# A two-layer pre-activation convolution: three engine loops turned by one stage, one activation table, and row loads put in another order

### What is the reference?

```python
# x: (16, 64, 224, 224) float32
def _gn(v, G=32, eps=1e-5):
    B_, C_, H_, W_ = v.shape
    g = v.reshape(B_, G, C_ // G, H_, W_)
    m = jnp.mean(g, axis=(2, 3, 4), keepdims=True)
    s = jnp.var(g, axis=(2, 3, 4), keepdims=True)
    return ((g - m) / jnp.sqrt(s + eps)).reshape(v.shape)

# layer 0: 3x3 convolution of 64 channels, with masks on the weight's two channel axes
x = x + masked_conv(_gn(x), weight, bias, channel_mask, input_channel_mask)
# layer 1: of the normed x, the first 16 channels go through a 1x31 and a 31x1 depthwise filter;
#          then a 1x1 convolution over all 64 channels, and an exact gelu
def _L1_conv_ref(x, w_1xk, b_1xk, w_kx1, b_kx1, w1, b1):
    x1, x2 = (x[:, :16], x[:, 16:])
    x1 = _dwconv(x1, w_1xk, b_1xk, [(0, 0), (15, 15)])
    x1 = _dwconv(x1, w_kx1, b_kx1, [(15, 15), (0, 0)])
    out = jnp.concatenate((x1, x2), axis=1)
    out = jnp.einsum('bchw,oc->bohw', out, w1[:, :, 0, 0]) + b1[None, :, None, None]
    return jax.nn.gelu(out, approximate=False)
x = x + _L1_conv_ref(_gn(x), ...)
```

### Which lines change?

TensorE, VectorE and ScalarE get a loop whose body is `phase(n)`, `between(n + 1)`, with `between(0)` in front of it and 13 turns instead of 14; SyncE and GpSimd keep the loop as it was. ScalarE begins every `between` with a gelu of one column into a scratch column, and the copy out of PSUM is an Identity activation instead of a copy. On SyncE, the statistics loads of chunks 16 and 17 go ahead of the wait for the stored planes, only 3 chunks of filtered rows are loaded at the end of `between`, and chunks 3 and 4 follow behind the first two restores in `phase`.

```diff
+        GATE, GATE2, WARM = 30, 31, 32
...
+        def images_turned(eng, phase, between):
+
+            phase(-1, False, True, True)
+            between(0, True, True)
+            with eng.Fori(0, NI - 3) as n:
+                phase(n, True, True, True)
+                between(n + 1, True, True)
+            phase(NI - 3, True, True, True)
+            between(NI - 2, True, False)
+            phase(NI - 2, True, True, False)
+            between(NI - 1, False, False)
+            phase(NI - 1, True, False, False)
...
# SyncE, phase
                 if mix:
                     for j in range(2):
                         restore(n, j)
+                        load_d(j + 3)
...
# SyncE, end of between
-                for u in range(4):
-                    sp.wait_ge(d_out[u], 1 + (n + 1) * 16 * QS)
-                for j in range(5):
-                    load_d(j)
                 if stats:
                     for k in range(SB, SB + 2):
                         load_stats(sp, n + 2, k, (0,))
+                for u in range(4):
+                    sp.wait_ge(d_out[u], 1 + (n + 1) * 16 * QS)
+                for j in range(3):
+                    load_d(j)
...
# ScalarE
             def between(n, conv, stats):
+                nc.scalar.activation(col(WARM), col(PW), ACT.Gelu)
...
-                    nc.scalar.copy(flat(pa[:, c % 4]), ps[0:HH, 4 + c % 2, 0:N]).then_inc(pa_done, 1)
+                    nc.scalar.activation(flat(pa[:, c % 4]), ps[0:HH, 4 + c % 2, 0:N], ACT.Identity).then_inc(pa_done, 1)
...
-            images(act, phase, between)
+            images_turned(act, phase, between)
...
-            images(pe, phase, between)
+            images_turned(pe, phase, between)
...
-            images(dve, phase, between)
+            images_turned(dve, phase, between)
```

More of the change, by code:

```diff
@@ L99, in conv_preact_kernel @@
         (MU, DM, SQ, VE, R0, NT), (MU2, DM2, SQ2, VE2, R02, NT2) = range(18, 24), range(24, 30)
-        GATE, GATE2 = 30, 31
+        GATE, GATE2, WARM = 30, 31, 32
         dt_, zt = work[0:HH], planes[0:HH]
```

### What did one profiled run look like?

How to read it: one execution, slowest core, us unless ns; L and a number is a source line. 1 busy time by engine, 2 the same in 40 slices (tenths; PEclk the granted TensorE clock), 3 DMA queues, 4 the chain that set the end, 5 groups by cost and what they waited for, 6 DMA issues and landing times.

```text
span 4003.7 us, 151857 instructions
## 1 busy us (share of the span) xinstructions
PE 3392.0 (85%) x60162; PEld 2480.8 (62%) x60162; DVE 2864.5 (72%) x4489; ACT 2189.9 (55%) x2845; POOL 883.3 (22%) x484
## 2 busy tenths in 40 slices
PE   1897969889798897969889798897979979799994
PEld 1675657657576565756657576565766656577670
DVE  5667858678586876858678586886858778585763
ACT  1335646466464655646556464655636556465655
POOL 0221313123131321303123031221303213131310
PEclk9998989999899998989989899898989999899995
DMA  9958788787888879888787888878888798886767
GB/s 218 226 130 239 222 223 247 204 252 215 224 242 228 240 215 243 226 216 245 212 243 217 222 241 222 241 212 231 239 220 239 212 250 223 223 248 192 206 173 199
DMA packets 422870, 892.68 MB, mean 223 GB/s; under 512 B 89412, under 2 KB 213444, under 8 KB 422084
## 3 DMA queue, kind: packets, MB, share of 16 engines
q1 hardware_dynamic: 256644, 532.41, 50.3%
q10 hardware_dynamic: 165440, 349.67, 30.8%
HBM read 569.77 MB, written 311.95 MB: 220 GB/s over the span
## 4 chain that ended last, share of the span: by engine, by line
PE 48%; DMA 20%; SPq 14%; issue 8%; DVE 5%; ACT 3%; ACTq 1%; POOL 0%; DVEq 0%; POOLq 0%
PE ps L586 36%; PE ps L614 7%; DMA planes<-s_x_split 5%; DMA s_dw_out<-work 5%; DMA x<-s_x_split 5%; SPq L240 3%; DMA gt<-in_x 3%; SPq L231 3%; PE ps L687 2%; PE ps L689 2%; SPq L225 2%; DMA x<-s_dw_out 2%; SPq L205 2%; SPq L216 2%; SPq L211 1%
## 5 line engine op out<-in xcount | busy, mean ns | idle before, releaser
L586 PE MATMUL ps<-zh,wt 64*64 64x448 f16 (+1 forms) x34560 | 1871.4, 344 | 46.5 <-DVE x L853 22.5
L586 PEld LDWEIGHTS ps<-zh,wt 64*64 64x64 f16 x34560 | 1220.2, 109 | 584.6 <-issue 265.6
L383 POOL TENSOR_TENSOR zl<-z,zh 128x896 f16<-128x896 f32 x448 | 866.2, 1933 | 2760.0 <-ACT z L417 2740.2
L586 PE MATMUL ps<-zl,wt 64*64 64x448 f16 (+1 forms) x17280 | 1087.9, 340 | 4.3 <-issue 4.3
L414 ACT ACTIVATE zh<-xt,v 128x896 f16<-128x896 f32 x448 | 509.3, 1137 | 464.9 <-PE ps L586 198.0
L586 PEld LDWEIGHTS ps<-zl,wt 64*64 64x64 f16 x17280 | 640.2, 108 | 193.1 <-issue 17.9
L614 PE MATMUL ps<-x,w1n 64*64 64x448 f32 x3584 | 491.6, 611 | 280.0 <-DMA x<-s_dw_out 161.9
L853 DVE SCALAR_TENSOR_TENSOR x<-ps,v,xt 64x448 f32<-64x448 f32 x896 | 612.2, 683 | 13.4
L842 DVE SCALAR_TENSOR_TENSOR gt<-gt,v,x 128x896 f32<-128x896 f32 x224 | 314.4, 1404 | 318.0 <-DMA x<-s_x_split 317.6
L861 DVE BATCH_NORM_STATS2 st<-x 128x6 f32<-128x448 f32 x896 | 516.5, 618 | 15.5
L417 ACT ACTIVATE z<-xt,v 128x896 f32<-128x896 f32 x448 | 501.6, 1120 | 0.0
(11 more groups left out here) (96 smaller groups left out, 2093.4 us busy)
## 6 DMA issues: line engine op xcount, KB each, us to landing
xt<-in_x SPq DMA_DIRECT2D x454, 224.0 KB, 4.1
xt<-in_x ACTq DMA_DIRECT2D x442, 224.0 KB, 4.2
xs<-in_x SPq DMA_DIRECT2D x244, 224.0 KB, 5.1
planes<-s_x_split SPq DMA_DIRECT2D x256, 196.0 KB, 5.8
s_dw_out<-work ACTq DMA_DIRECT2D x256, 196.0 KB, 5.4
x<-s_dw_out SPq DMA_DIRECT2D x896, 56.0 KB, 3.2
x<-s_x_split SPq DMA_DIRECT2D x896, 56.0 KB, 3.4
out_y<-gt SPq DMA_DIRECT2D x224, 224.0 KB
```

What stands on the lines that cost most here:

```text
L383: nc.gpsimd.tensor_tensor(zl[:, ring(c), 1:W + 1], z32[:, c % 2], zh[:, ring(c), 1:W + 1], ALU.subtract).then_inc(zl_done, 1)
L586: ins = nc.tensor.matmul(ps[tile_of(h, g), conv_bank(c) + g, e * W:(e + nr) * W], wt[halves[h], hl, 3 * ky + kx, :], zz[halves[h], row:row ...
```

### What were the times without the change?

| | us |
|---|---|
| time before, median of 3 runs (3984.33 to 4000.13) | 3985.02 |
| profiled execution, its own time | 4005.54 |
| its span | 4003.7 |
| PE busy (85% of the span) | 3392.0 |
| DVE busy (72%) | 2864.5 |
| ACT busy (55%) | 2189.9 |
| POOL busy (22%) | 883.3 |

### Did it help?

The edit hardly moved the run time (+0.37%).

The changed kernel is slower: 4008.55 us (median, 3993.99 to 4020.35) against 3993.02 us for the kernel before in the same series of runs (3977.66 to 4010.90). The ratio is 1.0037, with a 95% interval of 1.0024 to 1.0049, so about 0.0037 x 3993 = 15 us were lost, a little over 1 us in each turn of the image loop. 3977 us had been forecast.

What follows compares the result with a forecast made beforehand. The prediction took the waits for SyncE's planes and the first filtered rows as the bounds. From 3985 us, 18 us gained by the table load less about 10 for later rows gave 3977 us, range 3952 to 3997.

Steps and rivals of the forecast that it cites:

- the gain that did not come: Whole image loop, 14 turns: 18 us from the table load less about 10 for later rows, so 8 us gained.
- at their new place the turns should be hidden: Start of `phase`: the turned loops cost nothing, as TensorE idles 9.57 us until the first filtered rows land.
- the old place: Start of `between`, where the loop came round: turning counted as nothing, since ScalarE waits for planes from SyncE, whose loop stays.
- The forecast of 18 us from the table load: Start of `phase`: the gelu's 1.28 us table load between first and next mixed chunk goes in 14 turns, 18 us gained.
- The 0.5 to 1.0 us per image by which the rows were to land later: Start of `phase`: two statistics loads move ahead of the filtered rows' loads, costing 7 to 14 us over 14 images.
- loading three chunks of rows instead of five should free nothing: Start of `phase`: no gain, since the first restore needs the first mixed chunk, which ends just before the restore anyway.
- 18 us less 10: Sum over 14 turns: 18 us gained from the table load, less about 10 for later rows, 8 us gained.
- the forecast's strongest way to the other side: Loop's new head: table load stays right before the first gelu, rows land 1.5 us later per image, giving 4006 us.

### Why was the prediction wrong?

The main cause of the loss of 15 us is that the loops of TensorE, VectorE and ScalarE were turned. With those three loops put back, and the new order and the single table kept, the kernel took 1.0003 (0.9989 to 1.0018) of the time before; with them turned it takes 1.0037 (1.0024 to 1.0049). Turning the three loops in the kernel before, with nothing else, gave 1.0042 (1.0026 to 1.0059). Of the 31.5 us between the forecast of 3977 us and the 4008.55 us measured, 8 us are the starting value (3985.02 us, the median of three runs, where 19 runs gave 3993.02), 8 us the gain that did not come, and 15.5 us the loss.

The step that failed: "at their new place the turns should be hidden", because TensorE idles 9.57 us there until the first filtered rows land. The idle time does hide TensorE's own stall: with the three loops turned alone the first mix started at 68.2 us behind the convolution's last eviction, not 68.6. What it does not hide is the traffic of the turn. A loop's turn fetches instructions, and the fetches run through the DMA engines that bring the rows for which TensorE waits. In the 7.5 us from the first row load there were 0.15 instruction packets per image before and 3.5 with the three loops turned, and one of SyncE's row-load issues then took 1.59 us where it had taken 0.41. SyncE needed 5.6 us for ten row loads, not 4.8, and with the new order 3.65 us for six, not 2.69. The delay reached VectorE's first add by two ways. With the turn alone the restored rows, for which the add waits, stood behind SyncE's longer issues (3.1 us from the mix's start to the restore's issue, not 2.2), and the add came at 76.4 us behind the last eviction, not 74.8. In the changed kernel the restore follows the mix at once, but the mix itself started 5.9 us behind the first row load's issue, and 5.3 us with the loops put back, mostly because the second row load landed later; the add came at 75.1 and 74.5 us.

The Trainium skill, Runtime: NRT & Kernel Launch, section Instruction fetch mechanics, says that a taken branch to a target outside the loaded pages forces a DMA fetch of that page before execution goes on. The trace agrees: VectorE lost 3.70 us and SyncE 4.10 us at the old place, and the instruction packets moved with the turn. That a fetch holds up SyncE's issues, the kernel before shows without any turn: in the stretches where no loop comes round, SyncE's DMA issues took 1.09 us in the mean where they began during an instruction packet of queue q8, and 0.56 us elsewhere, and the long ones ended 0.37 us behind the packet's end. Why a packet does that, and how much of the rows' later landing is due to it, no run shows.

That the turns gain nothing at the old place was right. VectorE's numbers for the planes were ready 9.0 us behind the last eviction, not 14.6, and the first plane was still normed at 17.6 us (18.0 before): ScalarE waited for the planes' DMA, 19.68 us in one image, behind SyncE, whose loop was not turned and which lost 4.68 us to its own turn there. A kernel with SyncE's loop turned as well was not tried.

The forecast of 18 us from the table load (14 x 1.28 us) was right in what the load takes, and wrong in that it stood on the path. Taken away alone, it bought nothing: ratio 0.9999 (0.9982 to 1.0017). In the kernel before, the gelu's result and the restored rows meet in the first add, and the rows came last (the add was released by the restore's DMA). The forecast followed the gelu to the next mixed chunk and left out that the add also waits for the restored rows. With the new order the restored rows come first and the gelu last, and there the table load counts: the new order alone cost 1.0054, with the single table 1.0003, a difference of 0.0051, or 20 us (10 to 30 by the two intervals).

The 0.5 to 1.0 us per image by which the rows were to land later were too small by half or more. The first mixed chunk started 2.1 us later with the new order alone (70.7, not 68.6 us). Of these, 1.4 us are the longer way from the first row load's issue to the mix (5.6, not 4.2 us), behind the two statistics loads, and the rest falls ahead of that issue, where SyncE now waits for VectorE's statistics. Alone this was a loss of 0.54%, about 22 us, not the 7 to 14 us of the forecast.

That loading three chunks of rows instead of five should free nothing, since the restore has to wait for the first mix anyway, was wrong too: it left out how long the restore takes to land behind the other loads. With the old order the restore was issued 2.2 us behind the start of the mix (3.1 us with the loops turned) and landed 4.0 us later (5.0); with the new order alone it was issued 1.8 us behind that start, just behind the mix's end, and landed 2.6 us later. So the restored rows were there 1.7 us sooner behind the mix's start, which nearly pays for the mix's 2.1 us. This is also the likely reason why the new order, a loss by itself, shows no loss under the turned loops: with the old order put back the changed kernel took 1.0051 (1.0033 to 1.0070) of the time before, and 1.0037 (1.0024 to 1.0049) as it is.

So the sum in the forecast, 18 us less 10, came out as 20 less 22, or nothing (1.0003), and the turned loops, put down at nothing, cost the 0.34% that is left, 14 us. That the forecast's strongest way to the other side, 4006 us, came within 3 us of the time measured is luck in part: it had the rows landing late (1.5 us, where the first mix came 2.2 us later), but also the table load still ahead of the gelu, which was gone, and it put nothing on the turned loops.

### What carries over to other kernels?

A loop's turn costs its engine's stall and also the instruction fetches, and moving the turn into an idle engine's wait can put those fetches among the very DMAs that the wait is for. Look at the instruction queues in the window to which the turn is moved. Where two inputs meet in one instruction, a saving on one of them is worth only what the other one's wait leaves, so find the last releaser there before counting it. A change of three parts is best timed part by part and with each part left out: here the order and the table are worth nothing together, the order alone costs 0.5% and the table alone nothing.

### What did the runs show of the hardware that was not expected?

- One DMA issue on SyncE went from 0.41 us to 1.59 us when other engines came round their loops, though SyncE's own program was the same there.
- In the kernel before, away from the loops' turns, SyncE's DMA issues that begin during an instruction packet of queue q8 take 1.09 us in the mean, the others 0.56 us; the long ones end 0.37 us behind the packet.
- A turn of the loop cost VectorE 3.70 us and SyncE 4.10 and 4.68 us in the turns shown.
- From the first row load's issue to the first mix it took 4.2 us with the row loads first, and 5.6 us behind two statistics loads of 224 KB with the new order alone. The restore landed 4.0 us behind its issue with the old order and 2.6 us with the new one.
